# A four-layer graph network on 8 cores: root and shift of each norm as two GpSimd operations, group 0 loaded in pieces from two queues, and a new order of the work

### What does this kernel compute?

```python
def _layernorm(x, axis=-1, eps=1e-05):
    m = jnp.mean(x, axis=axis, keepdims=True)
    v = jnp.var(x, axis=axis, keepdims=True)
    return (x - m) / jnp.sqrt(v + eps)
...
x = _layernorm(x + _L0_gnn_ref(x, nodemask, adj, L0_gnn_W), axis=-1)   # softmax((x W) x^T * adj, masked) x
x = _layernorm(x + _L1_gnn_ref(x, adj, L1_gnn_weight, L1_gnn_bias), axis=-1)   # adj (x W) + b
x = _layernorm(x + _L2_gnn_ref(...), axis=-1)
    # conv1d (1 tap), bn, relu, conv1d (17 taps), bn, + x, relu -> x_conv
    # s = x w_se + b; A = exp(-|s_i - s_j|^2) * adj; x_nmp = A relu(x w_msg + b)
    # GRU cell on concat(x_conv, x_nmp) with state x
x = _layernorm(x + _L3_gnn_ref(x, adj, L3_gnn_W, L3_gnn_b), axis=-1)   # relu(D^-1/2 adj D^-1/2 (x W^T + b))
```

### What was edited?

The loads of group 0 are three: x transposed with adj (512 KB) first, then x, then adj transposed, each with a semaphore of its own, and each user waits for its own piece. The mask, the rows, w0 and the vectors are issued by ScalarE's queue. `root_norm` becomes `root` and `shift_mean`, which may stand apart in GpSimd's list; where VectorE applies a norm (the group 0 pieces of the first two norms, and the last piece of the last) no shift is computed. The low parts of the weights of the odd taps move from VectorE to GpSimd. The lists of all four compute engines are in a new order. The diff, with most of the lists left out:

```diff
-FIRST_OF_SUMS = SUM_A
+FIRST_ON_POOL = ODD_A
...
+        s_first_scores, s_first_x, s_first_adjt = sem("s_first_scores"), sem("s_first_x"), sem("s_first_adjt")
+        s_first = {XT: s_first_scores, ADJ: s_first_scores, X: s_first_x, ADJT: s_first_adjt}
...
+        def by_vector(i, a):
+            return a < Q if i < 2 else i == 3 and a == LAST[0]
+        def shifts_to(i, q):
+            pieces = FRONT if i < 2 else BACK
+            return sum(a < q and not by_vector(i, a) for a, _ in pieces)
...
-        def loaded(eng, g):
-            eng.wait_ge(s_in[g], 16)
+        def loaded(eng, kind, g):
+            eng.wait_ge(s_in[g] if g else s_first[kind], 16)
...
             eng.wait_ge(s_whi, i + 1)
-            if i < FIRST_OF_SUMS:
+            if i < FIRST_ON_POOL:
                 eng.wait_ge(s_wlo, i + 1)
             else:
-                eng.wait_ge(s_wlo_pool, i - FIRST_OF_SUMS + 1)
+                eng.wait_ge(s_wlo_pool, i - FIRST_ON_POOL + 1)
...
         def _(sp):
+            def load_part(g, first, last):
+                sp.dma_start(inputs[:, g, first:last + 1, :].rearrange("p k c -> p (k c)"),
+                             inputs_d[g * P:(g + 1) * P, first * W:(last + 1) * W]).then_inc(s_first[last], 16)
             def load(g):
                 sp.dma_start(inputs[:, g, :, :].rearrange("p k c -> p (k c)"), inputs_d[g * P:(g + 1) * P, :]).then_inc(s_in[g], 16)
-            sp.dma_start(mask_row, mask_d).then_inc(s_mask_in, 16)
-            sp.dma_start(rows_in[:, :], rows_d).then_inc(s_rows_in, 16)
-            sp.dma_start(w0[:, :], w0_d).then_inc(s_w0, 16)
-            load(0)
+            load_part(0, XT, ADJ)
+            load_part(0, X, X)
+            load_part(0, ADJT, ADJT)
             sp.dma_start(matrices[:, 0:4 * P], matrices_d[:, 0:4 * P]).then_inc(s_matrices, 16)
             sp.dma_start(staging[:, 0:U_IH_CONV * P], conv_d).then_inc(s_conv_w, 16)
-            sp.dma_start(vecs[:, :], vecs_d).then_inc(s_vecs, 16)
             sp.dma_start(matrices[:, 4 * P:4 * P + SE], matrices_d[:, 4 * P:4 * P + SE]).then_inc(s_w_se, 16)
...
-            spread_mask(0); spread_mask(1); spread_mask(2); spread_rows(); spread_mask(3); interp(0, 2); interp(2, 4)
-            scores(0, 2); scores(2, 4); turn_prob(0, 2); attend(0, 2); turn_prob(2, 4); attend(2, 4); interp(4, 8)
-            aggregate(0, 2); aggregate(2, 4); weigh1(0, 2); weigh1(2, 4); scores(4, 8); interp(8, 12); turn_x2(0)
-            centred_weights(); scores(8, 12); turn_prob(4, 8); conv1(0); attend(4, 8); message(0); taps(0, 0, 4)
-            taps(0, 4, 6); turn_prob(8, 12); taps(0, 6, 10); attend(8, 12); turn_v(0); aggregate(4, 8); interp(12, 16)
...
+            interp(0, 2); scores(0, 2); spread_mask(0); interp(2, 4); scores(2, 4); turn_prob(0, 2); spread_rows()
+            turn_prob(2, 4); attend(0, 2); spread_mask(1); attend(2, 4); centred_weights(); spread_mask(2)
+            spread_mask(3); aggregate(0, 2); aggregate(2, 4); weigh1(0, 2); weigh1(2, 4); interp(4, 8); scores(4, 8)
+            interp(8, 12); turn_x2(0); scores(8, 12); conv1(0); turn_prob(4, 8); message(0); attend(4, 8); taps(0, 0, 4)
+            turn_v(0); taps(0, 4, 6); taps(0, 6, 10); distance(0); taps(0, 10, 16); aggregate(4, 8); turn_prob(8, 12)
+            weigh1(4, 8); pass_messages(0); taps(0, 16, 26); attend(8, 12); turn_x2(1); gates_x(0, 4); interp(12, 16)
...
+            def fetch():
+                act.dma_start(w0[:, :], w0_d).then_inc(s_w0, 16)
+                act.dma_start(mask_row, mask_d).then_inc(s_mask_in, 16)
+                act.dma_start(rows_in[:, :], rows_d).then_inc(s_rows_in, 16)
+                act.dma_start(vecs[:, :], vecs_d).then_inc(s_vecs, 16)
...
-                act.wait_ge(s_shift[i], pieces_to(i, b))
+                act.wait_ge(s_shift[i], shifts_to(i, b))
...
-            take_mask(0); take_mask(1); take_inter(0, 2); take_mask(2); take_inter(2, 4); exps(0, 2); take_probT(0, 2)
-            high_parts(CONV1); exps(2, 4); high_parts(EVEN_A); take_probT(2, 4); take_rows(); high_parts(EVEN_B)
-            high_parts(ODD_A); high_parts(ODD_B); take_mask(3); take_agg(0, 2); take_inter(4, 8); take_agg(2, 4)
-            take_inter(8, 12); take_x2T(0); exps(4, 8); take_probT(4, 8); shift_x2T(0); take_h1(0); exps(8, 12)
-            take_probT(8, 12); high_parts(SUM_A); high_parts(SUM_B); relu_msg(0); norm0(4, 8); take_agg(4, 8)
...
+            fetch(); take_inter(0, 2); take_mask(0); take_inter(2, 4); exps(0, 2); take_probT(0, 2); exps(2, 4)
+            take_probT(2, 4); high_parts(CONV1); high_parts(EVEN_A); take_mask(1); take_mask(2); take_mask(3)
+            take_rows(); take_agg(0, 2); high_parts(EVEN_B); take_agg(2, 4); high_parts(ODD_A); take_inter(4, 8)
+            take_inter(8, 12); take_x2T(0); exps(4, 8); take_h1(0); take_probT(4, 8); high_parts(ODD_B)
+            high_parts(SUM_A); high_parts(SUM_B); relu_msg(0); take_v(0); take_sum(0); high_parts(GATES_A); shift_x2T(0)
+            high_parts(GATES_B); high_parts(GATES_C); norm0(4, 8); take_near(0); exps(8, 12); take_agg(4, 8); take_q(0)
...
-                free(dve, s_shift[i], pieces_to(i, b - slots(i)))
+                free(dve, s_shift[i], shifts_to(i, b - slots(i)))
+                free(dve, s_rstd[i], pieces_to(i, b - slots(i)))
...
-            masked_keys(); centre_matrix(); logits(0, 2); logits(2, 4); degrees(0); low_parts(CONV1); residual0(0, 2)
-            low_parts(EVEN_A); residual0(2, 4); moments(0, 0, 2); moments(0, 2, 4); norm0(0, 2); norm0(2, 4)
-            low_parts(EVEN_B); residual1(0, 2); residual1(2, 4); moments(1, 0, 2); moments(1, 2, 4); norm1(0, 2)
-            norm1(2, 4); logits(4, 8); low_x2T(0); logits(8, 12); low_h1(0); take_emb(0); residual0(4, 8)
-            moments(0, 4, 8); low_parts(ODD_A); bias_msg(0); degrees(1); residual0(8, 12); take_centred(); sum_h1(0)
-            low_parts(ODD_B); conv_odd(0); moments(0, 8, 12); residual1(4, 8); logits(12, 16); moments(1, 4, 8)
...
+            masked_keys(); degrees(0); logits(0, 2); logits(2, 4); residual0(0, 2); residual0(2, 4); moments(0, 0, 2)
+            centre_matrix(); moments(0, 2, 4); norm0(0, 2); norm0(2, 4); residual1(0, 2); residual1(2, 4)
+            moments(1, 0, 2); low_parts(CONV1); moments(1, 2, 4); norm1(0, 2); norm1(2, 4); logits(4, 8); low_x2T(0)
+            low_parts(EVEN_A); take_centred(); low_parts(EVEN_B); sum_h1(0); low_h1(0); take_emb(0); bias_msg(0)
+            residual0(4, 8); moments(0, 4, 8); logits(8, 12); conv_odd(0); degrees(1); near_neighbours(0)
+            residual1(4, 8); moments(1, 4, 8); low_nmp(0); residual0(8, 12); conv_even(0); low_x2T(1); degrees(2)
+            moments(0, 8, 12); conv_low(0); degrees(3); sum_h1(1); reset_gate(0, 4); keep(0, 4); take_emb(1)
...
-            def root_norm(i, a, b):
+            def root(i, a, b):
                 lo, n = slot(i, a), pieces_to(i, b)
                 c = slice(lo, lo + b - a)
@@ -1158,11 +1179,16 @@
                     pool.wait_ge(s_ones, 5)
                 pool.wait_ge(s_var[i], n)
                 pool.tensor_tensor(rstd[i][:, c], var[i][:, c], half[:, 0:b - a], ALU.pow).then_inc(s_rstd[i], 1)
+            def shift_mean(i, a, b):
+                lo, n = slot(i, a), pieces_to(i, b)
+                c = slice(lo, lo + b - a)
                 pool.wait_ge(s_mv[i], n)
                 held()
                 pool.tensor_scalar(minus_mean[i][:, c], mv[i][:, c, 0], -1.0, 0.0, ALU.mult, ALU.add).then_inc(s_mean[i], 1)
                 pool.wait_ge(s_rstd[i], n)
-                pool.wait_ge(s_mean[i], n)
+                pool.wait_ge(s_mean[i], shifts_to(i, b))
                 pool.tensor_tensor(shift[i][:, c], minus_mean[i][:, c], rstd[i][:, c], ALU.mult).then_inc(s_shift[i], 1)
...
-            clear(); affine_forms(); root_norm(0, 0, 2); root_norm(0, 2, 4); bias_x1(0, 2); bias_x1(2, 4)
-            root_norm(1, 0, 2); root_norm(1, 2, 4); tap_sums(SUM_A); tap_sums(SUM_B); distance_rows(0)
-            root_norm(0, 4, 8); low_parts(SUM_A); low_sum(0); bias_x1(4, 8); root_norm(0, 8, 12); low_parts(SUM_B)
-            low_parts(GATES_A); root_norm(1, 4, 8); low_parts(GATES_B); low_parts(GATES_C); conv_cross(0); low_h1(1)
...
-            residual3(8, 12); bias3(12, 14); bias3(14, 16); root_norm(3, 8, 12); root_norm(2, 12, 14)
-            scale_bias3(12, 14); root_norm(2, 14, 16); scale_bias3(14, 16); root_norm(3, 12, 14); root_norm(3, 14, 16)
+            clear(); affine_forms(); tap_sums(SUM_A); root(0, 0, 2); root(0, 2, 4); bias_x1(0, 2); bias_x1(2, 4)
+            tap_sums(SUM_B); root(1, 0, 2); root(1, 2, 4); distance_rows(0); low_parts(ODD_A); root(0, 4, 8)
+            shift_mean(0, 4, 8); low_parts(ODD_B); low_sum(0); low_parts(SUM_A); bias_x1(4, 8); low_parts(SUM_B)
+            low_parts(GATES_A); root(1, 4, 8); shift_mean(1, 4, 8); low_parts(GATES_B); low_parts(GATES_C)
```

(75 more changed lines are left out.)

9 lines of the change are left out of this document (removed).

### What did one profiled run look like?

One profiled execution on the slowest core, in us unless ns is written; L12 is line 12 of the kernel. 1 busy time (PEld: TensorE's weight loads), 2 busy tenths in 40 slices (PEclk: granted clock), 3 DMA queues, 4 the chain that ended last, 5 costly groups with the idle time before them and its releaser, 6 DMA issues.

```text
span 150.8 us, 2702 instructions; the slowest of 8 cores (148.8 to 150.8 us)
## 1 busy us (share of the span) xinstructions
PE 125.7 (83%) x805; PEld 110.1 (73%) x805; DVE 95.6 (63%) x332; ACT 82.1 (54%) x189; POOL 81.8 (54%) x159
## 2 busy tenths in 40 slices
PE   0876789469999999999999999999999999992510
PEld 0444538248988998889998889998879998981400
DVE  3106767685789756746983587854548666687561
ACT  3224913176587498946058882465688058550702
POOL 8100754740475957097669818747345876424523
PEclk9999999995999999999999999999999999999655
DMA  2899993000000000000000000000001000100012
GB/s 35 240 293 273 342 338 152 2 0 0 9 0 0 0 4 0 2 0 4 0 0 0 0 4 0 0 0 4 4 0 70 2 0 4 70 0 0 2 70 70
DMA packets 2178, 7.52 MB, mean 50 GB/s; under 512 B 498, under 2 KB 883, under 8 KB 1523
## 3 DMA queue, kind: packets, MB, share of 16 engines
q1 hardware_dynamic: 2164, 7.36, 15.1%
HBM read 6.31 MB, written 1.05 MB: 49 GB/s over the span
## 4 chain that ended last, share of the span: by engine, by line
PE 55%; issue 14%; POOL 12%; DVE 6%; ACT 6%; DMA 5%; SPq 1%; DVEq 0%; POOLq 0%
POOL rstd L1160 5%; DMA inputs<-in_inputs 5%; PE ps_n L381 4%; PE ps_n L383 4%; PE ps_n L382 4%; PE ps_r L381 4%; PE ps_r L383 3%; PE ps_r L382 3%; PE ps L441 3%; PE ps L487 2%; ACT x L781 2%; PE ps L448 2%; PE ps L430 1%; DVE logit L896 1%; PE ps L407 1%
## 5 line engine op out<-in xcount | busy, mean ns | idle before, releaser
L1160 POOL TENSOR_TENSOR rstd<-var,half 128x4 f32<-128x4 f32 (+1 forms) x20 | 19.0, 951 | 20.6 <-DVE var L856 19.0
L381 PE MATMUL ps_n<-h_hi,w_hi 128*128 128x256 f32 x72 | 21.1, 293 | 0.0
L383 PE MATMUL ps_n<-h_hi,w_lo 128*128 128x256 f32 x72 | 20.5, 285 | 0.0
L382 PE MATMUL ps_n<-h_lo,w_hi 128*128 128x256 f32 x72 | 20.5, 285 | 0.0
L781 ACT ACTIVATE x<-res,shift,rstd 128x128 f32<-128x128 f32 x38 | 15.7, 487 | 5.4 <-POOL shift L1166 5.2
L381 PEld LDWEIGHTS ps_n<-h_hi,w_hi 128*128 128x128 f32 x72 | 13.7, 190 | 0.5 <-issue 0.4
L382 PEld LDWEIGHTS ps_n<-h_lo,w_hi 128*128 128x128 f32 x72 | 13.6, 189 | 0.2
L383 PEld LDWEIGHTS ps_n<-h_hi,w_lo 128*128 128x128 f32 x72 | 13.6, 189 | 0.0
L1188 POOL TENSOR_TENSOR h_lo<-h,h_hi 128x512 fp32r<-128x512 f32 x3 | 3.9, 1309 | 13.2 <-ACT h_hi L715 13.2
L841 DVE BATCH_NORM_STATS2 stats<-res 128x6 f32<-128x128 f32 x48 | 10.7, 281 | 0.4
L381 PE MATMUL ps_r<-h_hi,w_hi 128*128 128x264 f32 x32 | 10.0, 311 | 0.4 <-DVE w_lo L833 0.4
(11 more groups left out here) (267 smaller groups left out, 406.3 us busy)
## 6 DMA issues: line engine op xcount, KB each, us to landing
inputs<-in_inputs SPq DMA_DIRECT2D x4, 1024.0 KB, 14.5
staging<-in_conv SPq DMA_DIRECT2D x1, 1152.0 KB, 11.9
out<-x SPq DMA_DIRECT2D x3, 256.0 KB, 2.0
staging<-in_gates SPq DMA_DIRECT2D x1, 576.0 KB, 14.1
matrices<-in_matrices SPq DMA_DIRECT2D x1, 256.0 KB, 8.1
out<-x SPq DMA_DIRECT2D x2, 128.0 KB, 1.8
w<-in_w SPq DMA_DIRECT2D x1, 64.0 KB, 2.1
inputs<-in_mask SPq DMA_DIRECT2D x1, 8.0 KB
```

The lines of the kernel that those rows point to most:

```text
L381: pe.matmul(ps, wh, hi, start=start, stop=False)
L382: pe.matmul(ps, wh, lo, start=False, stop=False)
L383: return pe.matmul(ps, wl, hi, start=False, stop=stop)
L1160: pool.tensor_tensor(rstd[i][:, c], var[i][:, c], half[:, 0:b - a], ALU.pow).then_inc(s_rstd[i], 1)
```

### How fast was the old version?

| | |
|---|---|
| median of 3 runs | 152.72 us (152.17 to 153.31) |
| the profiled execution's own time | 152.62 us |
| its span, slowest core | 150.8 us (cores 148.8 to 150.8) |
| busy: TensorE, VectorE, ScalarE, GpSimd | 125.7, 95.6, 82.1, 81.8 us |
| chain that ended last, by engine | PE 55%, issue 14%, POOL 12%, DVE 6%, ACT 6%, DMA 5% |
| loads of inputs, 1 MB each | x4, 14.5 us from issue to landing, median |
| load of the convolution's weights, 1.15 MB | 11.9 us from issue to landing |

### Did it help?

The kernel now needs 0.91% more time.

The changed kernel takes 154.16 us (153.49 to 155.3) against 152.72 us before: a ratio of 1.0091, 95% interval 1.0065 to 1.0118. It is 0.9% slower, where 2.6% faster had been forecast. Both are medians of eight executions. Its profiled span is 152.0 us on the slowest core (150.3 to 152.0) against 148.8 to 150.8 us.

What follows compares the result with a forecast made beforehand. A serial chain was taken to bound the kernel up to about 30 us, a full TensorE from 40 us. Gains 3.0 + 0.8 + 0.8 + 0.1 = 4.7 us, 0.7 us new idle time: 152.7 - 4.7 + 0.7 = 148.7 us, range 146.0 to 151.0.

Steps and rivals of the forecast that it cites:

- the serial chain: Up to about 30 us: the kernel waits on it, so time is won by starting it earlier if TensorE stays fed.
- TensorE's full stretch: From 40 us: TensorE is full, 19.59 of 20 us, so an earlier start pays if other engines keep it fed.
- the start: First load: x transposed and adj issued about 0.75 us, landing near 6 us, first matmul 3.0 us earlier.
- the tail: End of kernel: only the last scale moves, by 0.4 us, with TensorE busy until then; gain 0.1 us.
- The matrices and the convolution's weights: Loads: matrices move up by 1 us, still there before the first transpose of prob; weights land only 1 us earlier.
- The chain between the softmax pieces: First softmax: weight splits and degree sum leave the path between its two pieces; gain about 0.8 us.
- The early norms: Two early norms: second root no longer stands behind the first shift; 0.4 us each, gain 0.8 us.
- new idle time: TensorE, idle 1.5 us between 30 and 40 us before: casts and splits must be ready earlier; cost 0.7 us.
- one way to a slower kernel: GpSimd feeds group 0's taps and gates late, gaps over 6 us in TensorE's full stretch: 154.5 us; over 1% slower 0.04.

### Why was the prediction wrong?

The prediction was 148.7 us, the kernel takes 154.16 us, against 152.72 before. The step that failed is the serial chain from the first matmul to the first aggregation of layer two (`aggregate`): it was forecast to get shorter and got 3.7 us longer. The main cause is the new order of TensorE's list there. A second place of the new order, TensorE's full stretch, was taken as unchanged and costs 2.2 us. Against the kernel before, as medians over the eight cores, the start gives 2.0 us, this chain takes 3.7 us, the way from there to the first tap of the convolution gives 2.2 us, the full stretch takes 2.2 us and the tail gives 0.3 us: 1.4 us slower in all. So the first loss eats the gain, and the changed kernel reaches the first tap only level with the one before; the second makes it slower.

The first loss was tried. Four mask matmuls and a pair of row matmuls, 0.6 to 1.7 us each, had run from 4.5 to 8 us, while TensorE waited for its first load. In the changed kernel they stand between the steps of the one serial chain that sets the time up to there, and the two pieces of the first layer run one behind the other, with a wait of 0.47 us for ScalarE in each, and no longer side by side. From the first matmul to the first `aggregate` the chain takes 15.6 us instead of 11.9 us. Putting back the order of this stretch alone (TensorE's and ScalarE's steps up to the first `aggregate`, with the small loads ahead of the pieces on SyncE's queue) takes the kernel to 151.44 us, 0.9% faster than before and 2.7 us less than the changed one; its first tap is 2.3 us earlier. With the old loads and the new order it stays at 8.87 us from the first matmul to the first softmax-weighted sum (`attend`), for 5.77 before, so it is the order and not the loads. Mask matmuls and the loss of the side-by-side pieces were put back together, so their shares are read and not tried: on the slowest core the masks hold the chain by about 0.7 us at each of three places (10.43 to 11.15, 17.47 to 18.19, and 22.02 to 23.17 us, where the norm that `aggregate` reads began at 21.96 us and `aggregate` starts 0.5 us behind the start of that norm where the masks are ahead), and the two waits for ScalarE take 0.94 us. The row matmuls, 1.58 us of TensorE's time, cost little: they fill a wait for ScalarE's softmax, whose result came at 15.98 us.

Step by step:

- **The start, 3.0 us forecast, 2.0 us measured.** The half megabyte was expected at 6 us and landed at 6.6 us (median of the cores). And a term was missing: the first matmul also needs w0, the 64 KB of layer one's weights. Alone and ahead on SyncE's queue it took 2.1 us from issue to landing; on ScalarE's queue, beside the first piece, 6.8 us:

```profile
inputs<-in_inputs SPq DMA_DIRECT2D x1, 512.0 KB, 6.6
...
w<-in_w ACTq DMA_DIRECT2D x1, 64.0 KB, 6.8
```

  On the slowest core it is w0 that the first matmul at 7.58 us waited for. The packets of the two loads lie mixed in the trace, there from 3.40 to 7.11 us, and both land at about the same time, 6.6 and 6.8 us (medians). The Trainium skill, "DMA: Bandwidth & Descriptors", section "Queues, rings and completion order", says that each DMA engine goes round robin between the queue rows that it has work for; by that a small load in a second queue shares the engines with the large one and is not served ahead of it, and the trace agrees. The matrices and the convolution's weights, forecast 1 us earlier, landed 1.0 and 0.8 us later than before (10.6 and 14.8 us, medians, for 9.6 and 13.9).

- **The chain between the softmax pieces, 0.8 us gain forecast, 3.1 us loss to the first `attend` and 0.6 us more to the first `aggregate`.** This is the step that failed. The weight splits and the degree sum did leave VectorE's path there, but the prediction looked at VectorE's list only. It did not place the mask and row matmuls, which the diff moves from the head of TensorE's list into its middle, on the new time axis. The length of each stood in the trace of before.

- **The early norms, 0.8 us gain forecast, none measured.** The second root no longer stands behind the first shift: true. But with the shifts gone GpSimd's next two long additions also start earlier, and fall on VectorE's applications of the norm: the four took 3.17 us together instead of twice 0.60 us. With this part alone in the kernel before it took 153.54 us, ratio 1.0035 (1.0001 to 1.0069). In the changed kernel the new order moves these additions away, and the applications are at 0.60 us for each pair; but there the second variance ends only at 29.44 us, behind a weight split that VectorE's list now puts between the variances, and the root has no lead to win.

- **From the first `aggregate` to the first tap, 0.7 us of new idle time forecast, 2.2 us gained.** The new order has its good part here: 13.7 us instead of 15.9. How much of that is the order and how much TensorE's clock, no run separates. In this stretch every core of the kernel before also had a granted clock of 0.57 to 0.79 between 30 and 38 us (for instance 0.50, the lower of the two levels, 1.2 GHz, from 36 to 38 us on its slowest core), and every core of the changed kernel 1.00. What such a spell can cost here shows where only the norm's operations were split: the core that stood at 0.50 until 38.9 us took 4.7 us from `conv1(0)` to the first tap, six others, back at 1.00 by 35.4 us, 3.8 to 3.9 us.

- **TensorE's full stretch, taken as unchanged, 2.2 us lost.** The claim was that an earlier start is won whole, as TensorE was busy 19.59 of 20 us. It was busy 19.47 of 20 us in the changed kernel, but from the first tap to the last transpose of `y` it took 101.1 us for 98.9. With all parts of the change but the order that stretch takes 98.4 us, so the order makes this loss too. 0.9 us is one wait for the convolution's epilogue on VectorE, which now stands behind a residual and a variance of another group, and 0.6 us more goes to waits of the last two pieces for VectorE's `y`, the output of layer three. With this and the order of the last gates put back the kernel took 153.29 us, 0.6 us less in that stretch, as two waits of 0.4 us took their place further on. What makes the remaining 1.6 us was not tried, but the traces say that it is waits too. If every matmul of this stretch is set at the median distance from start to start of its shape and neighbours, both kernels come to 93.5 us; waits and late starts are 5.6 us before and 7.8 us in the changed kernel (medians of the cores), many of them under 0.4 us. The changed list also goes more often between fp32 and fp32r matmuls (45 for 37), but that is not it: at such a change the last fp32 matmul of 128 columns and the first fp32r one of 256 columns took 31 and 205 ns from start to start, together as much as 112 and 122 ns inside a row of their kind.

- **The tail, 0.1 us forecast, 0.3 us measured** from the last transpose of `y` to the end of TensorE.

The forecast had named one way to a slower kernel, GpSimd feeding the taps late with gaps of over 6 us. Its time, 154.5 us, is near the measured one by luck, as its cause is not there: the waits of the taps and gates for GpSimd's low parts are 0.3 us in all.

### What carries over to other kernels?

When a load is to come earlier, list first what the engine did in the wait for it: that work was free, and in a new order it has to stay in what is left of the wait, or go where the engine is idle, not between the links of the chain. What stands in front of a late step is not yet what it waited for: here the row matmuls filled a wait for another engine, and the masks did not. A gain is read on the axis of the slowest chain, list by list for every engine in it; one list that improves says nothing about the others. And a cost removed from an engine that works through a fixed list moves everything behind it, so see what its next long operation will then meet on the other engine.

### What did the runs show of the hardware?

- VectorE's applications of a norm (`tensor_scalar` of 128x128 from SBUF to SBUF) took 0.35 us each by themselves (0.60 us a pair) and 1.27 and 1.30 us beside GpSimd additions of 128x512 (1.24 us each). In the changed kernel a variance of 128x4 took 0.98 us beside an addition of 1.04 us that had started 0.08 us earlier, where 128x2 took 0.17 us by itself. VectorE seems to be held for the rest of the other's instruction (read from these durations, not tried). The Trainium skill, "SBUF — State Buffer", section "Who interferes with whom", says that `tensor_scalar` can enter a mode with two ports, which shares a pair with GpSimd as a lock for the whole instruction; these durations agree.
- A 64 KB load in packets of 512 bytes took 6.8 us on a second queue beside a 512 KB load, and 2.1 us ahead of the 1 MB load on one queue, in the kernel before (1.9 to 2.9 us where it stood ahead of the 512 KB load). In these runs a second queue gave a small load no priority.
- The half clock level cost nothing that could be seen where TensorE waits anyway. In the kernel with the masks first, five of the eight cores had a granted clock of 0.50 from 16 to 24 us and the other three 1.00; TensorE was busy 5.7 of these 8 us on the five and 5.4 to 5.6 on the three, and the five ended at 148.5 to 148.9 us, the three at 148.9 to 149.8. Where TensorE is full it does cost: with only the norm's operations split, the core at 0.50 until 38.9 us took 99.1 us from the first tap to the last `turn_y`, six others 98.3 to 98.4 us.
